# Attention kernel: row maxima nine instead of six steps ahead, the maxima row copied three steps after its products, and the first products of a block moved one and two steps back

**Profiler page.** The page is one execution under the profiler, slowest core; times in us unless marked ns, Lnnn a source line. Parts: engine busy times, 40 slices in busy tenths (PEclk is TensorE's granted clock), DMA queues, the critical chain, the costliest instruction groups (busy, mean ns, idle before and its releaser), DMA issues.

```text
span 6047.1 us, 126248 instructions
## 1 busy us (share of the span) xinstructions
PE 5763.1 (95%) x37248; PEld 4525.3 (75%) x37248; DVE 4292.9 (71%) x8278; ACT 3746.8 (62%) x7187; POOL 3034.7 (50%) x3196
## 2 busy tenths in 40 slices
PE   7999999999999999999999999999999999999999
PEld 5778967788677886778867788677886778867787
DVE  7963689646896468964699546995459954699555
ACT  5874468644686447864378643786437864378643
POOL 5870358702587025861268612686126861268611
PEclk9999999999999999999999999999999999999999
DMA  0000000000000000000000000000000000000000
GB/s 29 1 1 1 1 29 1 1 1 1 29 1 1 1 4 26 1 1 1 11 19 1 1 1 11 19 1 1 1 13 17 1 1 1 15 15 1 1 1 14
DMA packets 22936, 42.42 MB, mean 7 GB/s; under 512 B 4005, under 2 KB 5743, under 8 KB 22383
## 3 DMA queue, kind: packets, MB, share of 16 engines
q1 hardware_dynamic: 22382, 35.76, 1.8%
HBM read 18.98 MB, written 16.78 MB: 6 GB/s over the span
## 4 chain that ended last, share of the span: by engine, by line
PE 86%; ACT 5%; DVE 4%; issue 4%; SPq 0%; DMA 0%; DVEq 0%; POOL 0%; POOLq 0%; ACTq 0%
PE bank L395 8%; PE bank L408 8%; PE bank L409 7%; PE bank L468 7%; PE bank L605 7%; PE bank L438 7%; PE bank L492 4%; PE bank L697 4%; PE bank L728 4%; PE bank L677 2%; PE bank L687 2%; PE bank L679 1%; PE bank L512 1%; PE bank L567 1%; PE bank L504 1%
## 5 line engine op out<-in xcount | busy, mean ns | idle before, releaser
L1175 DVE TENSOR_TENSOR PL<-bank,PH 128x512 fp32r<-128x512 f32 x2048 | 1391.8, 682 | 99.1 <-ACT PH L904 97.3
L1137 DVE TENSOR_REDUCE mx<-bank 128x1 f32<-128x512 f32 x2048 | 1384.6, 682 | 78.8 <-PE bank L395 75.8
L904 ACT ACTIVATE PH<-bank 128x512 fp32r<-128x512 f32 x2048 | 1225.5, 598 | 134.9 <-ACT bank L894 16.8
L894 ACT ACTIVATE bank<-bank 128x512 f32<-128x512 f32 x2048 | 1205.2, 588 | 152.8 <-PE bank L409 149.3
L1497 POOL TENSOR_TENSOR sumA<-sumA,PH 128x512 f32<-128x512 f32 x896 | 1174.9, 1311 | 118.9 <-ACT PH L904 110.3
L1497 POOL TENSOR_TENSOR sumB<-sumB,PH 128x512 f32<-128x512 f32 x768 | 996.9, 1298 | 30.2 <-ACT PH L904 30.0
L395 PE MATMUL bank<-PhS,ThH 128*128 128x512 f32 x2048 | 833.2, 415 | 47.1 <-DVE mx L1137 36.2
L408 PE MATMUL bank<-ThH,PhS 128*128 128x512 f32 x2048 | 836.3, 408 | 37.9 <-DVE PL L1175 35.6
L468 PE MATMUL bank<-PH,gA 128*128 128x512 f32 x2048 | 816.3, 399 | 1.2 <-ACT YH L887 1.1
L438 PE MATMUL bank<-PL,gA 128*65 128x512 f32 x2048 | 812.9, 397 | 1.8 <-DVE PL L1175 1.4
L409 PE MATMUL bank<-ThL,PhA 66*128 66x512 f32 x2048 | 813.4, 397 | 0.0
(11 more groups left out here) (248 smaller groups left out, 11458.2 us busy)
## 6 DMA issues: line engine op xcount, KB each, us to landing
X_sb<-x SPq DMA_DIRECT2D x64, 256.0 KB, 3.0
out<-oo SPq DMA_DIRECT2D x64, 256.0 KB, 2.4
w<-w SPq DMA_DIRECT2D x1, 576.0 KB
w<-w SPq DMA_DIRECT2D x1, 288.0 KB
wkv<-wkv SPq DMA_DIRECT2D x1, 128.0 KB
dnm_sb<-dnm SPq DMA_DIRECT2D x1, 69.0 KB
wlastH_sb<-wlastH SPq DMA_DIRECT2D x1, 65.0 KB
ident_sb<-ident SPq DMA_DIRECT2D x1, 64.0 KB
```

The costliest lines, as they stand in the source:

```text
L894: act.activation(psS[T % NS][:, :], psS[T % NS][:, :], ACT.Exp).then_inc(exp_done, 1)
L904: act.activation(PH[:, T % NPH, :], psS[T % NS][:, :], ACT.Copy).then_inc(ph_done, 1)
L1137: v.reduce_max(mx8[:, j % 2, t, k:k + 1], psA[s % 2][:, :], AX.X).then_inc(a_used, 1)
L1175: v.tensor_tensor(PL[:, T % NPL, :], psS[T % NS][:, :], PH[:, T % NPH, :].bitcast(f32), ALU.subtract).then_inc(pl_done, 1)
```

**Old kernel.**

| what | value |
|---|---|
| time, median of 3 runs | 6052.17 us (6046.68 to 6058.71) |
| profiled execution, its own time | 6048.88 us |
| its span | 6047.1 us |
| PE busy | 5763.1 us (95%) |
| PEld busy | 4525.3 us (75%) |
| DVE busy | 4292.9 us (71%) |
| ACT busy | 3746.8 us (62%) |
| POOL busy | 3034.7 us (50%) |
| L1175, DVE, the low part PL, x2048 | 1391.8 us, 682 ns each |
| L1137, DVE, the reduction of a maxpass tile, x2048 | 1384.6 us, 682 ns each |
| L904 and L894, ACT, PH and the exponential, x2048 each | 1225.5 and 1205.2 us |
| L875, ACT, waiting for the row products of L402 | 98.1 us, 64 times |
| granted PE clock, mean | 0.995 |

**Task.**

```python
def _L0_conv_ref(x, w_theta, w_phi, w_g, w_last):
    B, C, H, W = x.shape            # 8, 128, 64, 64
    xf = x.reshape(B, C, H * W)
    theta = jnp.einsum('kc,bcn->bkn', w_theta, xf)
    phi = jnp.einsum('kc,bcn->bkn', w_phi, xf)
    g = jnp.einsum('kc,bcn->bkn', w_g, xf)
    attn = jax.nn.softmax(jnp.einsum('bkn,bkm->bnm', theta, phi), axis=-1)
    y = jnp.einsum('bnm,bkm->bkn', attn, g)
    out = jnp.einsum('ck,bkn->bcn', w_last, y).reshape(B, C, H, W)
    return out + x
...
x = _L0_conv_ref(x, ...)   # then _L1_conv_ref, _L2_conv_ref, _L3_conv_ref
```

**Modification.** Three things change. `LEAD` goes from 6 to 9, and `ROW_STEP`, where PE makes the row, from 28 to 25. The ACT copy of the row goes from one step behind `ROW_STEP` (29) to step 28, three steps behind. At a block's start (blocks 1 to 7) the first product of the high part is made in step 1 instead of step 0, and the first one of the low part in step 2 instead of step 1; `save_high` moves behind the exponential of step 1, and `save_low` behind the maximum of step 0. The semaphore a_used now counts in threes.

```diff
-ROW_STEP = 28
-LEAD = 6
+ROW_STEP, ROW_COPY = 25, 28
+LEAD = 9
...
             def maxpass(g, j, s):
                 if s >= 2 or not is_first(j):
-                    pe.wait_ge(a_used, g * MC + (s - 1))
+                    pe.wait_ge(a_used, g * (3 * MC) + 3 * (s - 1))
...
+            def high(T):
+                i = T % MC
+                pe.matmul(psYH[:, :], gA[:, i, 1:2 * CB + 1], PH[:, T % NPH, :], start=i == 0, stop=i == MC - 1).then_inc(pvH_done, 1)
...
-                    if T >= 1:
+                    if is_first(j) and i >= 1 or i == 0 and T >= 1 or i >= 3:
+                        low(b, T - 1)
+                    elif i == 2:
+                        low(b, T - 2)
                         low(b, T - 1)
...
+                    if i == 0 and not is_first(j):
+                        continue
                     pe.wait_ge(ph_done, g * MC + (i + 1))
-                    if i == 0 and not is_first(j):
+                    if i == 1 and not is_first(j):
                         pe.wait_ge(yH_saved, g)
+                        high(T - 1)
                     if i in DIRECT:
                         pe.matmul(psYL[0:CB + 1, :], onecol[:, :], PH[:, T % NPH, :], start=False, stop=False)
-                    pe.matmul(psYH[:, :], gA[:, i, 1:2 * CB + 1], PH[:, T % NPH, :], start=i == 0, stop=i == MC - 1).then_inc(pvH_done, 1)
+                    high(T)
...
-                    if i == ROW_STEP + 1 and not is_last(j):
+                    if i == ROW_COPY and not is_last(j):
                         row(g + 1, columns(j + 1))
                     if is_last(j) and i in PAD_STEPS:
                         padded1(b, PAD_STEPS.index(i))
+                    if i == 1 and not is_first(j):
+                        save_high(g - 1, j - 1)
...
                     act.activation(PH[:, T % NPH, :], psS[T % NS][:, :], ACT.Copy).then_inc(ph_done, 1)
-                    if i == 0 and not is_first(j):
-                        save_high(g - 1, j - 1)
...
-                v.reduce_max(mx8[:, j % 2, t, k:k + 1], psA[s % 2][:, :], AX.X).then_inc(a_used, 1)
+                v.reduce_max(mx8[:, j % 2, t, k:k + 1], psA[s % 2][:, :], AX.X).then_inc(a_used, 3)
...
-                v.wait_ge(a_used, b * (NB * MC) + (j + 1) * MC)
+                v.wait_ge(a_used, b * (3 * NB * MC) + 3 * (j + 1) * MC)
...
-                    if i == 0 and not is_first(j):
-                        save_low(b, j - 1)
                     to, s = ahead(T + LEAD - 1)
                     if to < NB:
                         maximum(b, to, s)
                         if s == MC - 1:
                             maxima(b, j + 1)
+                    if i == 0 and not is_first(j):
+                        save_low(b, j - 1)
```

**Estimate beforehand.** DVE was taken to set the pace of blocks 0 to 6. The terms, -3.3 - 0.5 + 1.8 - 0.2 = -2.2 us a batch, -18 us for 8, gave 6034 us, range 6016 to 6057.

**After the run.** The kernel needs nearly the same time, 0.19% more.

| | kernel before | changed kernel |
|---|---|---|
| time, median (lowest to highest) | 6052.07 us (6046.68 to 6058.71, 20 runs) | 6063.62 us (6056.11 to 6071.44, 20 runs) |
| ratio, 95% interval | 1 | 1.0019 [1.0012, 1.0025] |
| profiled execution, its own time | 6048.88 us | 6070.64 us |
| its span | 6047.1 us | 6068.8 us |
| its mean granted PE clock | 0.995 | 0.991 |

The change made the kernel slower by 0.19%, some 11.6 us; 6034 us had been forecast. The profiled execution of the changed kernel lies 7 us above its median, so its 21.7 us of extra span overstate the difference.

What follows compares the result with a forecast made beforehand.

Steps and rivals of the forecast that it cites:

- The forecast gain at the block starts and the row copy: Starts of 6 blocks: shorter DVE waits at the YL copy and row copy win about 0.3 + 0.25 us each, 3.3 a batch.
- One maximum ahead of the YL copy covers its wait, 0.3 us: Block start on DVE: the YL copy's 0.26 us wait for the last low product is covered, about 0.3 us a block.
- the waits behind the output products were to stay as they were: Steps 5 and 9 of a block: the waits at the output products stay, so no gain or loss there.
- With the row ready early, the row copy hardly holds PL back, 0.25 us won: PL behind the ACT row copy: ACT no longer waits for PE, winning 0.25 of the 0.33 us lost per block.
- The cost at the start: Ahead of a batch's first PL: three more maxima on DVE, already last to arrive, cost about 1.8 us a batch.
- The forecast tail gain: Block ending in the maximum-free tail may give 0.5 us; three more maximum-free steps of block 6 return 0.2 us.
- The strongest counter-case of the prediction: Late ACT delays PL again or PE's doubled products delay a maximum; only start cost remains, about 6063 us; slower: 0.12.

**Why the prediction was wrong.**

**The main cause** of the slower time is the longer lead of the row maxima. It puts three more maxima ahead of the first PL of each of the 8 images, where DVE is the last to arrive. With PE kept busy by spare matmuls in both kernels, so that the clock held, the first PL came 7.98 us after the maxima were joined with the change and 5.78 us without it. That is 2.2 us an image, 17.6 us in all, of which counting in threes makes some 0.12 us an image. The changed kernel with spare matmuls then took 6042.55 us, the kernel before with them 6028.41 us, 14.1 us less. With the later block start and the lead left at six steps the kernel took 6032.02 us; with the longer lead and the block start as before, 6074.02 us, against 6052.56 us. Both of these also count the semaphore in threes, which by itself left the time where it was (6052.71 against 6054.83 us, ratio 1.0).

**The forecast gain at the block starts and the row copy, 0.55 us a block, is the step that failed.** Blocks 1 to 5 went from 42.74 to 42.67 us, so 0.07.

- *One maximum ahead of the YL copy covers its wait, 0.3 us* came true at that place: the step with the YL copy went from 2.12 to 1.79 us, 0.33 less. What failed is that the waits behind the output products were to stay as they were. The step behind the first of them went from 1.53 to 1.73 us (its wait in one block that was looked at, from 0.25 to 0.42), so 0.20 of the 0.33 were lost again. Counting in threes alone brought that step to 1.66 us, and the later block start on top of it to 1.79 us.
- *With the row ready early, the row copy hardly holds PL back, 0.25 us won* was wrong. PL still waited 0.31 us, and the steps from the joining of the maxima to the row copy took 0.05 us a block more, not 0.25 less. The row products hold up PE's next scores whether or not anyone waits for the row: ACT's 1.09 us of idle time at the copy became 1.11 us at the scores. The copy came 1.8 us after that and added its 0.59 us while ACT was still behind. With the later block start and a lead of six, which has the copy right after the products, PL waited 0.23 us.
- The change also makes a semaphore count in threes, which the forecast put at nothing. Done alone, that added some 0.08 us to each of blocks 1 to 6, 0.50 us an image, 4 us in all: DVE's semaphore instructions rose from 1655 to 3703.
- The gains of the block start and of the lead were taken as separate, but both work on the same wait. With the threes alone the step with the YL copy took 2.13 us, with the longer lead 2.00, with the later block start 1.79, and with both 1.79 as well. So 0.13 us a block, some 6 us in all, can be won only once. By their times the two changes would nearly cancel against the threes alone (20.7 us less and 21.3 us more); together they cost 11 us. The wait that both shorten can account for about half of that gap; the rest was not followed.

**The cost at the start** was right in kind and too small: 1.8 us an image were forecast from the 0.60 us between free-running tiles. But there the maxima don't run freely: the three of the kernel before took 2.04 us, which puts their starts 0.68 us apart, and the six of the changed kernel took 4.12 us, 0.69 us apart. The stage grew by 2.2 us.

**The clock was left out.** Ahead of the first PL, PE makes one matmul for each of the maxima and otherwise waits. With three more of them it waits longer, and in the changed kernel the granted clock fell to 0.50, which is 1.2 GHz, behind the joining of the maxima in 4 of 8 images. In the kernel before, and in the three others with a lead of six and no spare matmuls, it fell there in none of 32. In the first image DVE then waited 1.36 us for a maxpass tile at 1.2 GHz. With the spare matmuls the clock stayed at 1.00 there, and that wait was 0.34 us. The Trainium skill says, on the page "TensorE: Matmul & The Clock Gate" under "What's actually happening", that the slow clock is the default and that activity releases it; the two traces agree, with 0.50 behind the sparse matmuls and 1.00 with the spare ones added. Over all runs the mean granted clock was 0.9918 with the change and 0.9931 without. A straight line through all runs of all kernels, each with its own level, gives 4.5 us for 0.001 of clock, so about 6 us of the loss. That is an estimate, and most of it can't be put down to the lead. The profiled execution of the changed kernel ran 44 us more at 1.2 GHz, and the four falls behind the joining are only 14 of them. Just ahead of the joining, in code that the lead doesn't touch, the clock fell in 3 images before, in 6 with the change, but also in 5 with the later block start and in 7 with the threes alone, whose mean was 0.9922. Another 20 us are three falls some 20 us behind the end of the loop of layer 2, where the kernel before has none and the threes alone have five. The shares can't be told apart from one trace each.

**The forecast tail gain was not there.** 0.5 us were forecast for the block start ahead of the tail without maxima and 0.2 us for three more steps without a maximum in block 6. Block 0 and block 6 have to be taken together, as the YL copy that marks their ends moved by a maximum between them. With the clock held they changed by +0.30 and -0.47 us, and block 7 by +0.10: less than 0.1 us won.

**An untouched loop hid part of the loss.** The loop of layer 2 took 90.1 instead of 91.8 us in images 2 to 8, some 12 us in all, with the same instructions at the same clock. Counting in threes alone brought it to 90.0 us too, while 16 empty instructions put ahead of it left it at 91.8 us. But the spare matmuls in the kernel before, which counts in ones, brought it to 89.2 us, so the threes are one way to that gain and not its cause. That it is due to where the code lies was only argued, and one attempt to show it failed. It also means that the 20 us gained with the later block start and a lead of six, which look like the forecast 18 us, are no proof of it: the attention is shorter by only 6.6 us than in the kernel before, and the loop gives 12. Against the threes alone the block start is worth 11 us in the attention.

**The balance.** With the clock held, the attention takes 1.80 us more per image (345.47 against 343.67), +14.4 us, some 5 of which are the threes. The loop gives back 12, the lower clock costs 6: +8 us. Measured were +11.6 us. The remaining 3 us were not followed further; single runs of the kernel before differ by far more with the clock (6038.70 to 6059.79 us). The strongest counter-case of the prediction named a time near 6063 us with only the start's cost left (its own 1.8 less 0.2 us an image would give 6065). The time came out so by luck: the start cost more, the threes, the clock and the loop were in neither sum, and they happened to cancel.

**What to carry to other kernels.**

Work that is made "further ahead" in a pipeline isn't free where the pipeline fills: each step of lead stands once more ahead of the first result, every time the pipeline starts, and where it left TensorE half idle here, the fast clock was lost in 4 of 8 images just as the dense part began. A wait that is covered at one place on an engine that sets the pace has to be followed to the next place where that engine waits for the same partner, before it is counted as won. Before a small difference is put down to the edited lines, compare the stages that weren't edited: here one of them moved by as much as the whole result. And where two parts of a change are tested one at a time, hold each against a kernel that has everything else the two share: the semaphore that counts in threes was in both.

**What the runs showed of the hardware.**

- The granted clock fell though TensorE never idled for long. Ahead of the fall between 76 and 77 us in the changed kernel it had gaps of 0.34 to 0.69 us between pairs of matmuls. Two spare matmuls behind each of them kept the clock at 1.00 there in all 8 images, and with five more in an earlier gap they made the kernel before faster by 24 us (6028.41 against 6052.56 us), of which some 18 us (2.6 us in each of 7 images) lie in the loop of layer 2 that got faster along with it.
- Two executions of one kernel differ by the share of the time that the clock was down: among 18 runs of the kernel before, the one at 0.996 took 6038.7 us and those at 0.992 took 6055 to 6060 us.
- A semaphore that DVE raises by 3 instead of 1 showed up as one more instruction for each maximum, and blocks 1 to 5 took 42.83 instead of 42.74 us.
- A hardware loop with the same instructions ran at 2.94, 2.87 or 2.84 us an iteration, depending on changes far away from it; what decides is open.
